# Another order for the steps of two interleaved stages, and the router's four products in four column groups

**Trace summary.** One profiled execution on the slowest core, in us unless ns is written; L12 is line 12 of the kernel. 1 busy time (PEld: TensorE's weight loads), 2 busy tenths in 40 slices (PEclk: granted clock), 3 DMA queues, 4 the chain that ended last, 5 costly groups with the idle time before them and its releaser, 6 DMA issues.

```text
span 3721.8 us, 54714 instructions
## 1 busy us (share of the span) xinstructions
PE 3450.4 (93%) x17304; PEld 2011.3 (54%) x17304; DVE 2398.8 (64%) x11486; ACT 1967.6 (53%) x5952; POOL 167.1 (4%) x270
## 2 busy tenths in 40 slices
PE   6779999999999999999999999999999999999978
PEld 5445655556555465655546565555656555565535
DVE  1574948668494765848577584866749486684832
ACT  3445565554555555465555556555455655545523
POOL 0000000000000000000000000000000000000000
PEclk6889999999999999999999999999999999999989
DMA  6000000000000000000000000000000000000000
GB/s 189 23 1 24 5 2 24 7 24 7 13 14 4 23 7 23 7 7 21 4 23 7 23 7 6 20 5 23 7 24 5 2 24 7 24 7 5 11 3 6
DMA packets 51387, 61.90 MB, mean 17 GB/s; under 512 B 13305, under 2 KB 43676, under 8 KB 50588
## 3 DMA queue, kind: packets, MB, share of 16 engines
q1 hardware_dynamic: 51100, 58.42, 4.7%
HBM read 33.25 MB, written 8.39 MB: 11 GB/s over the span
## 4 chain that ended last, share of the span: by engine, by line
PE 63%; DVE 19%; issue 9%; ACT 7%; SPq 1%; POOL 1%; DVEq 0%; POOLq 0%; ACTq 0%
PE bank L877 21%; PE bank L804 10%; PE bank L701 6%; PE bank L814 6%; PE score L652 5%; PE score L664 4%; DVE left L1209 3%; DVE left L1219 3%; PE bank L686 3%; DVE prob L1229 2%; DVE top L1206 2%; DVE top L1216 2%; ACT prob L1001 2%; PE bank L723 2%; PE bank L860 2%
## 5 line engine op out<-in xcount | busy, mean ns | idle before, releaser
L1001 ACT ACTIVATE prob<-score,neg_max 128x128 f32<-128x128 f32 x2048 | 655.6, 377 | 521.3 <-DVE neg_max L1212 447.6
L804 PE MATMUL bank<-hB,w_m 128*128 128x512 f32 x1024 | 475.3, 603 | 16.0 <-ACT hB L985 9.8
L892 PE MATMUL bank<-w_e,hidden 128*128 128x256 f32 x1536 | 361.3, 380 | 21.2 <-DVE xnb L1378 21.2
L877 PE MATMUL bank<-hB,w_e 128*128 128x512 f32 x768 | 365.7, 598 | 0.0
L877 PE MATMUL bank<-xnb,w_e 128*128 128x512 f32 x768 | 362.5, 594 | 0.0
L1016 ACT ACTIVATE probT<-score 128x1024 f32<-128x1024 f32 x256 | 263.9, 1031 | 157.8 <-PE score L664 157.8
L1102 ACT ACTIVATE z<-bank,vectors 128x128 f32<-128x128 f32 x896 | 257.7, 379 | 164.6 <-PE bank L877 153.2
L664 PE MATMUL score<-ident,prob 128*128 128x128 f32 x2048 | 273.6, 278 | 61.9 <-DVE prob L1229 59.7
L664 PEld LDWEIGHTS score<-ident,prob 128*128 128x128 f32 x2048 | 240.9, 143 | 165.7 <-issue 81.3
L652 PE MATMUL score<-kM,qT 32*128 32x256 f32 x2048 | 302.3, 407 | 13.5 <-ACT probT L1016 8.2
L892 PEld LDWEIGHTS bank<-w_e,hidden 128*128 128x128 f32 x1536 | 276.9, 190 | 65.6 <-DVE xnb L1378 25.3
(11 more groups left out here) (191 smaller groups left out, 4907.0 us busy)
## 6 DMA issues: line engine op xcount, KB each, us to landing
x_in<-in_x SPq DMA_DIRECT2D x16, 512.0 KB, 3.9
ctx_a<-in_ctx SPq DMA_DIRECT2D x16, 512.0 KB, 4.0
ctx_b<-ctx_a SPq DMA_DIRECT2D x16, 512.0 KB, 2.9
ctxT_b<-ctxT_a SPq DMA_DIRECT2D x16, 512.0 KB, 3.7
out<-xnb SPq DMA_DIRECT2D x64, 128.0 KB, 1.7
w_ada<-in_L_xcond_w_ada SPq DMA_DIRECT2D x1, 2304.0 KB, 8.8
w_m<-in_L_xcond_w_m SPq DMA_DIRECT2D x1, 2048.0 KB, 13.9
e<-in_L_xcond_e_w SPq DMA_DIRECT2D x3, 512.0 KB, 7.2
```

Of the source, the lines that this page charges most:

```text
L804: last = mm(ps[:, :], w_m1[:, kk, c0:c0 + P], hB[:, kk, :], start=kk == 0, stop=kk == KC - 1)
L877: last = mm(bank[b][:, :], w[:, k0 + kk, c0:c0 + P], source[:, kk, :], start=k0 + kk == 0, stop=k0 + kk == 2 * KC - 1)
L892: mm(o, hidden[:, j, k * P:(k + 1) * P], w, start=j == chunks[0], stop=False)
L1001: last = f_(prob[:, k % 2, j, :], score[:, k % 2, j, :], ACT.Exp, scale=float(D) ** -0.5, bias=neg_max[:, k % 2, j:j + 1], **kw)
```

**Timings so far.**

| what | value |
|---|---|
| median of three runs | 3711.72 us (3704.84 to 3716.74) |
| the profiled execution's own time | 3723.92 us |
| its span in the profile | 3721.8 us |
| TensorE (PE) busy | 3450.4 us, 93% |
| weight loads (PEld) busy | 2011.3 us, 54% |
| VectorE (DVE) busy | 2398.8 us, 64% |
| ScalarE (ACT) busy | 1967.6 us, 53% |
| GpSimd (POOL) busy | 167.1 us, 4% |
| chain that ended last, by engine | PE 63%, DVE 19%, issue 9%, ACT 7% |
| a round with both stages, from the profile's windows (2003 to 2222 us) | 219.0 us, of which TensorE busy 208.38, VectorE 149.28 |
| mean granted clock of TensorE | 0.975 of full speed |

**Computes.**

```python
def layer_0(x, mod, context, ...):            # C = 256, H = 16, TOPK = 16, HID = 1024
    m = silu(mod) @ w_ada + b_ada             # nine shifts, scales and gates
    h = self_attn(ln(x) * (1 + sc_msa) + sh_msa);         x = x + h * g_msa
    h = topk_cross_attn(ln(x) * (1 + sc_mca) + sh_mca, context); x = x + h * g_mca
    h = swiglu(ln(x) * (1 + sc_mlp) + sh_mlp);            x = x + h * g_mlp
    return x

def layer_1(x, global_anchor, prototype_bank, ...):   # E = 3, RH = 512
    nx = layer_norm(x, ln_gamma, ln_beta)
    weights = softmax((nx @ Wq) @ (bank @ Wk).T / 16)
    evidence = weights @ (bank @ Wv)
    combined = concatenate([nx, evidence, anchor], -1)
    router_probs = softmax(combined @ router_W + router_b, -1)
    h = silu(einsum('btc,ecr->bter', combined, e_w1) + e_b1)
    routed = sum((einsum('bter,erh->bteh', h, e_w2) + e_b2) * router_probs[..., None], -2)
    g = sigmoid(silu(combined @ gate_w1 + gate_b1) @ gate_w2 + gate_b2)
    return x + g * (routed @ out_w + out_b)
```

**Patch.** Four things are changed. `BESIDE` is another table of the same length and sum, so every engine's order of steps is another one. The router's four products (two of the normalised rows, two of the evidence) are no longer accumulated into the three rows `ps[0:3]` of one bank, but each is written by itself into its own 32 rows of the bank; the router's weights are padded with zeros from 3 to 32 columns for that. ScalarE adds the bias on all 128 rows, TensorE transposes all 128 rows, with 128 columns a sequence where there were 3, and VectorE adds up the four partial logits with one more reduction. The maximum and the subtraction then read the sum in SBUF and no longer PSUM, and a new semaphore `centred` tells ScalarE when to take the exponential.

```diff
-BESIDE = [1, 1, 1, 0, 1, 0, 2, 1, 0, 2, 1, 0, 0, 1, 1, 1, 2, 0, 3, 1, 0, 1, 2, 0, 2, 2, 0, 1, 0, 1, 1, 0, 0,
-          2, 2, 0, 2, 5, 0, 2, 3, 2, 0, 3, 3, 1, 2, 1, 1, 4, 2, 4, 0, 1, 3, 0, 0, 1, 0, 2, 0, 1, 2, 0, 1, 0,
-          0, 0, 0, 1, 0, 0]
+BESIDE = [1, 1, 0, 1, 1, 0, 1, 2, 0, 1, 1, 0, 0, 2, 0, 2, 1, 0, 4, 2, 1, 1, 1, 0, 1, 2, 0, 1, 0, 1, 0, 0, 1, 2,
+          2, 1, 2, 2, 0, 3, 4, 2, 0, 3, 2, 0, 3, 2, 1, 4, 2, 1, 1, 2, 1, 0, 2, 1, 1, 2, 0, 1, 0, 0, 4, 0, 0, 0,
+          0, 0, 0, 0]
...
-        w_r = sb("w_r", [P, 2 * KC, E])
+        w_r = sb("w_r", [P, 2 * KC, 32])
...
-        router_b = sb("router_b", [E, NG, G])
+        router_b = sb("router_b", [P, NG, G])
...
-        logitT = th[0:E, 0, :]
+        logitT = th[:, 0, :]
...
-            sp.dma_start(w_r[:, 0:KC, :], r_w[:, 0:KC, :]).then_inc(s_main_b, 16)
+            sp.dma_start(w_r[:, 0:KC, 0:E], r_w[:, 0:KC, :]).then_inc(s_main_b, 16)
...
+            pool.memset(w_r[:, :, :], 0.0).then_inc(s_const, 1)
+            pool.memset(router_b[:, :, :], 0.0).then_inc(s_const, 1)
...
                         if kk >= KC:
                             has(use_b("evidence", kk - KC))
                         source = hB if kk < KC else evT
-                        last = mm(ps[0:E, :], w_r[:, kk, :], source[:, kk % KC, :], start=kk == 0,
-                                  stop=kk == 2 * KC - 1)
+                        last = mm(ps[32 * kk:32 * kk + 32, :], w_r[:, kk, :], source[:, kk % KC, :], start=True, stop=True)
                     last.then_inc(f, 1)
                 elif name == "router_turn":
                     ps, f = fill_b(("router", 1))
                     has(use_b("router", 0))
                     for b in range(G):
-                        last = nc.tensor.transpose(ps[:, b * E:(b + 1) * E], logitT[:, b * P:(b + 1) * P],
-                                                   ident[0:E, 0:E])
+                        last = nc.tensor.transpose(ps[:, b * P:(b + 1) * P], logitT[:, b * P:(b + 1) * P], ident[:, :])
                     last.then_inc(f, 1)
...
                 elif name == "router":
                     ps, d = take(use_b("router", 0))
                     for b in range(G):
-                        last = f_(logitT[:, b * P:(b + 1) * P], ps[0:E, b * P:(b + 1) * P], ACT.Identity,
+                        last = f_(logitT[:, b * P:(b + 1) * P], ps[:, b * P:(b + 1) * P], ACT.Identity,
                                   bias=router_b[:, now[0] - 1, b:b + 1])
                     last.then_inc(d, 1)
                 elif name == "router_turn":
-                    b, n = use_b("router", 1)
-                    act.wait_ge(drained[b], n + 1)
+                    act.wait_ge(R["centred"], now[0])
                     f_(l_exp[:, :, :], logit[:, :, :], ACT.Exp).then_inc(R["lexp_ready"], 1)
...
                 elif name == "router_turn":
                     ps, d = take(use_b("router", 1))
-                    logits = ps[:, 0:G * E].rearrange("p (b e) -> p b e", b=G)
-                    after(step(v.tensor_reduce(l_max[:, :], logits, AX.X, ALU.max)))
-                    v.tensor_tensor(logit[:, :, :], logits, l_max[:, :].unsqueeze(2).to_broadcast([P, G, E]),
-                                    ALU.subtract).then_inc(d, 1)
+                    v.tensor_reduce(logit[:, :, :], ps[:, :].rearrange("p (b k e) -> p b e k", b=G, k=2 * KC)[:, :, 0:E, :],
+                                    AX.X, ALU.add).then_inc(d, 1)
+                    b, n = use_b("router", 1)
+                    dve.wait_ge(drained[b], n + 1)
+                    after(step(v.tensor_reduce(l_max[:, :], logit[:, :, :], AX.X, ALU.max)))
+                    v.tensor_tensor(logit[:, :, :], logit[:, :, :], l_max[:, :].unsqueeze(2).to_broadcast([P, G, E]),
+                                    ALU.subtract).then_inc(R["centred"], 1)
```

More of the change, by code:

```diff
@@ L338, in program @@
                  "scored maxed exped picked turned copied inverted widened valued inv_copied o_ready dve_step act_step "
-                 "th_ready hidden_ready wmax_ready wgt_ready lexp_ready "
+                 "th_ready hidden_ready wmax_ready wgt_ready centred lexp_ready "
                  "gate_ready summed x_loaded loaded moved").split()
@@ L412, in _ @@
                 if n_small == N_SMALL - 3:
-                    sp.wait_ge(s_const, 4)
+                    sp.wait_ge(s_const, 6)
                 sp.dma_start(dst, src, allow_slow_non_contiguous=True).then_inc(s_small, 16)
@@ L482, in _ @@
             pool.memset(bias_rows[:, :], 0.0).then_inc(s_const, 1)
-            pool.wait_ge(s_const, 4)
+            pool.memset(w_r[:, :, :], 0.0).then_inc(s_const, 1)
+            pool.memset(router_b[:, :, :], 0.0).then_inc(s_const, 1)
+            pool.wait_ge(s_const, 6)
             pool.affine_select(out=ident[:, :], in_=ident[:, :], compare_op=ALU.not_equal, fill=1.0, base=0,
@@ L489, in _ @@
                     .then_inc(s_const, 1)
-                pool.wait_ge(s_const, 6 + i)
+                pool.wait_ge(s_const, 8 + i)
             pool.tensor_copy(row_of[:, :, :], row_of32[:, :, :]).then_inc(s_const, 1)
@@ L614, in setup_product @@
                 last.then_inc(s_fill, 1)
-            pe.wait_ge(s_const, 5)
+            pe.wait_ge(s_const, 7)
             pe.wait_ge(s_dve, 1)
@@ L955, in setup_drain @@
                 elif name == "evidence_router":
-                    last = f_(w_r[:, KC:, :].rearrange("p c n -> p (c n)"), ps[:, 0:KC * E], ACT.Copy)
+                    last = f_(w_r[:, KC:, 0:E], ps[:, 0:KC * E].rearrange("p (c e) -> p c e", c=KC), ACT.Copy)
                 elif name == "anchor":
@@ L959, in setup_drain @@
                 elif name == "anchor_router":
-                    last = f_(router_b[:, :, :], ps[0:E, 0:B].rearrange("p (n g) -> p n g", g=G), ACT.Identity,
+                    last = f_(router_b[0:E, :, :], ps[0:E, 0:B].rearrange("p (n g) -> p n g", g=G), ACT.Identity,
                               bias=b_r[:, 0:1])
@@ L1384, in round_ @@
                 if r == 0:
-                    dve.wait_ge(s_const, 10)
+                    dve.wait_ge(s_const, 12)
                 if r == 1:
@@ L1404, in _ @@
             done(v.scalar_tensor_tensor(cond_silu[:, :], cond_th[:, :], 1.0, cond[:, :], ALU.add, ALU.mult))
-            dve.wait_ge(s_const, 5)
+            dve.wait_ge(s_const, 7)
             for e in range(2):
```

**Forecast.** The prediction took TensorE and VectorE to have no slack behind the router, so its earlier end shortens the round: 2.6 us a round, 39 in fifteen, plus 1.5 in the last, about 40 us, 3712 to 3672 us (3645 to 3698).

**Effect.** The kernel now needs 2.2% less time.

The changed kernel takes 3628.93 us (median of four runs, 3627.91 to 3630.21) against 3711.96 us (median of four) of the kernel before: a ratio of 0.9778, 95% interval 0.9761 to 0.9795, or 83 us less. The profiled execution has a span of 3625.9 us. The first of the page's lines gives busy time, share and instructions of each engine; the second the chain that ended last.

The account below looks back on a forecast made before the run.

Parts of the forecast that it names:

- The terms on TensorE: Around the router: products 1.7 us and idle 0.78 us saved, transposes and exponentials 0.3 us each lost, layer-norm wait 0.7 us saved.
- the router at 1.9 us: Router's four products: three run together in about 1 us, the last waits for ScalarE's evidence copy; 1.7 us gained from 3.60.
- 0.78 us ahead of the evidence: TensorE's idle time before the evidence, covered because the new table puts the scores between turned weights and evidence.
- 0.7 us of the wait before the layer norm's transposes: Later layer-norm transpose lets the first stage's residual end earlier, so some 0.7 of 1.78 us before the transposes goes.
- the transposes 0.3 us longer: Behind the router, the logits' transposes become 128 columns wide and cost 0.3 us more.
- the logits' wait for the bias: Behind the router's products, the wait of 1.29 us was to stay as it was.
- the 0.3 us that it charged for ScalarE's exponentials: At the router, ScalarE's bias follows its exponentials in the new order, costing 0.3 us.
- the sum: Savings per round with both stages, from the router and the wait before the layer-norm transposes: 2.6 us, 39 us in fifteen.
- the 35 us that the forecast called without slack: Behind the router, 2125 to 2160 us: TensorE busy for 35.00 us, VectorE for 33.63, so an earlier router moves both.
- TensorE's saved time, 2.6 us: Around layer norm and router: an earlier router end moves both engines and the round with it, 2.6 us a round.
- The feared case: First half's exponentials, maxima and MLP drains collide, 3.5 us more a round, ending at 3724 us; chance of slower 0.05.

**Why the time fell by twice the forecast.**

**The main cause.** The new table took waits away from VectorE. In each of the fifteen rounds with both stages, the stretch from the second attention half's first top-16 instruction to the last pick is one chain on VectorE, whose queue runs in order; its length is its work plus its waits. The waits in it fell from 6.41 to 1.78 us, and the stretch from 105.97 to 101.33 us. The MLP's stretch at the start of the round, up to the cross-attention's keys, lost 0.90 us on TensorE. Together that is 5.5 of the 5.63 us by which an undisturbed round (one in which the granted clock stayed at 2.4 GHz) is shorter, 213.50 us where it was 219.13. Fourteen of the rounds have this shape, which makes 79 of the 83 us measured, and stage B alone at the end went from 156.61 to 153.86 us. The fifteenth round took 220.89 us before and 211.05 now, at granted clocks of 0.956 and 0.976; how much of that is the order's is not shown. The two profiled executions lie 95.9 us apart, more than the medians, since the one before (3723.92 us) was long for its kernel. The Trainium skill, "Perfetto Trace Analysis", section "Optimization Strategy", advises to look for the gaps of the engine that binds in a regime and for what ends each; the trace agrees, with 4.63 us of VectorE's gaps behind 4.64 us of time, although TensorE was busy for all of the 35 us behind the router.

**The terms on TensorE were right.** The forecast had the router at 1.9 us instead of 3.60: it took 1.80. It had 0.78 us ahead of the evidence covered: it was. It had 0.7 us of the wait before the layer norm's transposes saved: 1.78 us went and 1.19 came at the queries, 0.59 saved. It had the transposes 0.3 us longer: 0.25. It had the logits' wait for the bias unchanged at 1.29 us: 1.32. Only the 0.3 us that it charged for ScalarE's exponentials did not come.

**The step that failed is the sum.** It took 2.6 us a round from the router's products and the entries between layer norm and router, and nothing from the other entries, although the whole table is another one. That left out 3.0 of the 5.63 us. With the first thirty entries alone put back in the changed kernel, the round grew by 0.88 us and the time from 3628.9 to 3642.6 us. With the eight entries around the last experts (52 to 59) alone put back, VectorE's wait for the last hidden product returned with 1.65 us and the round grew by 1.47 us. These two, 2.35 us a round or 35 us in fifteen, were not in the sum. The second one's wait stood in the trace before: VectorE waited 1.34 us for that product, behind the 35 us that the forecast called without slack.

**The middle was counted on the wrong engine, though not by much.** The forecast took TensorE's saved time, 2.6 us, as the round's. What counts is VectorE's wait for the logits: 3.48 us before, 0.66 now, and 0.28 more for their exponentials, which are now taken a half unit ahead of their use. With 0.19 us for an exponential these waits are 3.29 us shorter, where the forecast had 2.6 us. With the middle entries (31 to 44) put back and the new router kept, VectorE waited 2.60 and 0.28 us again and the round grew by 2.43 us; TensorE's covered waits would have made it 1.5.

**The column groups are the smaller part.** Alone, with the old table, they took the kernel from 3715.2 to 3687.5 us, and some of that went with a higher granted clock; an undisturbed round was 1.06 us shorter. The table alone took it to 3641.0 us, 4.41 us a round. The two add up to 5.47 of the 5.63 us. Of TensorE's 1.8 us saved in the product the old order lets 1.06 through, since the last product there waits for evidence that ScalarE copies behind its exponentials.

**The feared case did not come.** The forecast's strongest way to a slower kernel was that exponentials, maxima and the MLP's drains collide in the first attention half. The MLP's stretch, which holds that half, became 0.90 us shorter.

**What stays open.** Two waits of TensorE that return with the first thirty entries make 0.72 of the 0.90 us of the MLP's stretch; the other 0.2 us belong to no wait that the trace names. Why the kernels differ in granted clock is not shown.

**What to carry to other kernels.**

Where two interleaved stages share in-order engines, follow the engine whose chain spans the stretch and add up its waits, even if another engine is busy all the time: here 4.63 us fewer waits on VectorE made the stretch 4.64 us shorter. When an order of steps changes as a whole, go through every wait on that chain, not only those beside the code that changed too; a step moved behind one more piece of ready work (here the last hidden product) can lose its wait (1.47 us a round here). A shorter product is worth only as much as the next engine's order lets through: here 1.06 of 1.8 us.

**What the runs showed of the hardware that was not expected.**

Runs of one kernel differed by up to 19 us, and TensorE's mean granted clock with them: the kernel before took 3723.33 us at 0.975 and 3704.14 at 0.980. The clock also differed between kernels that do the same work in another order, 0.976 to 0.977 for the change and 0.980 to 0.982 with the table's entries from the 45th on put back, so that 1.50 us a round, 22 us in fifteen, showed as 6.5 us in the medians.

The changed kernel's busy times (TensorE, weight loads, VectorE, ScalarE, GpSimd; the granted clock is the third number from the end) show one fall of the clock in another round, and last the same part of the undisturbed round:

```profile
2064.00:2072.00 8.00, 6.67 (x45) 4.14 (x46) 5.29 (x36) 4.57 (x12) 0.00 (x0) 1.00 0.29 117
2073.00:2076.00 3.00, 3.00 (x4) 1.00 (x3) 2.97 (x22) 1.14 (x4) 0.00 (x0) 0.50 0.51 159
2076.00:2088.00 12.00, 12.00 (x35) 5.81 (x34) 11.35 (x72) 7.70 (x23) 0.00 (x0) 1.00 0.01 5
...
2921.69:2929.69 8.00, 6.67 (x45) 4.14 (x46) 5.29 (x36) 4.57 (x12) 0.00 (x0) 1.00 0.29 116
```

From 2073 to 2076 us half the clock was granted, 1.2 GHz, and that round (1976.11 to 2191.29) took 215.18 us instead of 213.50. TensorE was busy for 6.67 of the 8 us ahead of it, with the wait of 1.32 us behind the router among them. The same 8 us of the undisturbed round have the same busy times and the same wait, and there the clock did not fall; so these busy times don't tell which round loses the clock, and why it fell in one alone is not shown. The Trainium skill, "TensorE: Matmul & The Clock Gate", section "What's actually happening", names two states, 1.2 and 2.4 GHz; the trace agrees, with 0.50 in that stretch and 1.00 on either side. Comparing undisturbed rounds, and medians only with their clocks beside them, is what made the small experiments readable.
